# Axial attention block: the softmax product of the first six phases on GpSimd instead of VectorE

## What was changed

In the phases 0 to 5 VectorE stops after the reciprocal of the row sums. GpSimd does the product of the exponentials and the reciprocals for step g + 1, once in each step, and signals `prob_made` in VectorE's place. In GpSimd's list the product stands behind `columns_lo` (k = 0 and 2) and `rows_lo(2q + 1, 1)` (k = 1), and ahead of `rows_lo(2q + 2, 0)` (k = 3) and the work on the MLP weights. The product of the very first step (g = 0), and those from the phase 6 on, stay on VectorE.

```diff
-            def softmax_c(g):
+            def softmax_c(g, whole=True):
                 dve.wait_ge(exped, g + 1)
                 nc.vector.tensor_reduce(row_sum[:, :], expd[:, :].rearrange("p (n j) -> p n j", j=L), AX_X,
                                         ALU.add).then_inc(summed, 1)
@@
                 nc.vector.reciprocal(row_rec[:, :], row_sum[:, :]).then_inc(inverted, 1)
+                if not whole:
+                    return
                 dve.wait_ge(inverted, g + 1)
@@
                     probs_lo(g)
                     if ahead:
-                        softmax_c(g + 1)
+                        softmax_c(g + 1, not isinstance(q, int) or q >= LAG)
@@
+            def product(g):
+                pool.wait_ge(inverted, g + 1)
+                pool.wait_ge(pt_done, g)
+                nc.gpsimd.tensor_tensor(prob[:, :, 0:L], expd[:, :].rearrange("p (n j) -> p n j", j=L),
+                                        row_rec[:, :].unsqueeze(2).to_broadcast([QR, 8, L]),
+                                        ALU.mult).then_inc(prob_made, 1)
+
             def phase(q, later, c=None):
@@
                     if c is not None and k >= 2:
                         split_hidden(c, k)
+                    if isinstance(q, int) and q < LAG:
+                        product(4 * q + k + 1)
                     if later and k == 3:
                         rows_lo(2 * q + 2, 0)
```

## What the kernel has to compute

```python
def _mha(x, qw, qb, kw, kb, vw, vb, pw, pb, rel):
    q = _conv1x1(qw, qb, x).transpose(0, 2, 1, 3).reshape(Bx, Hx, NH, HD, Wx)   # NH = 4, HD = 128, Wx = 56
    k = ...                                                                    # k and v alike
    att = jnp.einsum('bhndi,bhndj->bhnij', q, k) * HD ** (-0.5)
    att = jax.nn.softmax(att + bias[None, None], axis=-1)
    out = jnp.einsum('bhnij,bhndj->bhnid', att, v)
    return _conv1x1(pw, pb, out) + x

ax, ay = jnp.split(x, 2, axis=1)
ax = _mha(ax, ..., rel_x)
ay = _mha(ay.transpose(0, 1, 3, 2), ..., rel_y).transpose(0, 1, 3, 2)
net = _conv1x1(cp_w, cp_b, jnp.concatenate([ax, ay], axis=1)) * ls1[None] + x
h = jax.nn.gelu(_conv1x1(m1_w, m1_b, net), approximate=False)
return _conv1x1(m2_w, m2_b, h) * ls2[None] + net
```

## Where the time went without the edit

| | before |
|---|---|
| time, median of 3 | 1866.67 us (1864.14 to 1870.12) |
| profiled execution | 1867.22 us, span 1865.4 us |
| PE (TensorE matmul) busy | 1822.5 us, 98% |
| DVE (VectorE) busy | 1674.8 us, 90% |
| ACT (ScalarE) busy | 1283.1 us, 69% |
| POOL (GpSimd) busy | 691.2 us, 37% |
| `prob` product on DVE, whole kernel | 224 times, 1061 ns each |
| `x_lo` on POOL, same number of columns | 112 times, 1288 ns each |
| mean granted TensorE clock | 0.997 |

### Profiler output for the unedited kernel

How to read it: one execution, slowest core, us unless ns; L and a number is a source line. 1 busy time by engine, 2 the same in 40 slices (tenths; PEclk the granted TensorE clock), 3 DMA queues, 4 the chain that set the end, 5 groups by cost and what they waited for, 6 DMA issues and landing times.

```text
span 1865.4 us, 54544 instructions
## 1 busy us (share of the span) xinstructions
PE 1822.5 (98%) x18208; PEld 1657.8 (89%) x18208; DVE 1674.8 (90%) x2783; ACT 1283.1 (69%) x2508; POOL 691.2 (37%) x568
## 2 busy tenths in 40 slices
PE   7888999999999999999999999999999999999998
PEld 5677999999999999999999999999999999999877
DVE  6889999999999999999999999999999999999865
ACT  4767777777776777777777767776777777777631
POOL 1422433433333333333333333333333333333343
PEclk9999999999999999999999999999999999999999
DMA  4111112121211111111212121111111121212111
GB/s 131 41 31 41 61 51 69 49 69 49 69 44 59 54 59 59 59 59 49 69 49 69 49 67 43 62 55 59 59 59 59 49 69 49 69 46 67 38 60 50
DMA packets 54275, 107.26 MB, mean 58 GB/s; under 512 B 7632, under 2 KB 27088, under 8 KB 54224
## 3 DMA queue, kind: packets, MB, share of 16 engines
q1 hardware_dynamic: 54080, 106.56, 18.1%
q10 hardware_dynamic: 144, 0.02, 0.0%
HBM read 80.86 MB, written 25.69 MB: 57 GB/s over the span
## 4 chain that ended last, share of the span: by engine, by line
PE 92%; DVE 3%; issue 2%; DMA 1%; POOL 1%; ACT 1%; SPq 0%; DVEq 0%; ACTq 0%
PE ps_score L405 11%; PE ps_mlp L366 11%; PE ps_mlp L364 11%; PE ps_mlp L365 11%; PE ps_z L437 10%; PE ps_un L364 10%; PE ps_un L366 10%; PE ps_un L365 10%; PE ps_pt L416 6%; DVE z_lo L854 1%; DVE score L811 1%; DVE row_max L816 1%; PE ps_z L364 0%; DVE hid_hi L905 0%; ACT u L634 0%
## 5 line engine op out<-in xcount | busy, mean ns | idle before, releaser
L1032 POOL TENSOR_TENSOR xt_lo<-xt,xt_hi 128x512 fp32r<-128x512 f32 x112 | 144.1, 1287 | 439.9 <-ACT xt_hi L646 439.9
L634 ACT ACTIVATE u<-ps_un,u_bias 128x448 f32<-128x448 f32 x448 | 266.6, 634 | 27.6 <-PE ps_un L366 22.5
L854 DVE TENSOR_TENSOR z_lo<-ps_z,z_hi 128x448 fp32r<-128x448 f32 x448 | 256.9, 615 | 0.2 <-ACT z_hi L666 0.2
L364 PE MATMUL ps_un<-z_hi,o_lo 128*128 128x224 f32 x896 | 245.6, 274 | 9.6 <-DVE z_lo L854 7.9
L666 ACT ACTIVATE z_hi<-ps_z 128x448 fp32r<-128x448 f32 x448 | 220.5, 544 | 37.9 <-PE ps_z L437 33.9
L365 PE MATMUL ps_un<-z_lo,o_hi 128*128 128x224 f32 x896 | 245.9, 274 | 0.0
L366 PE MATMUL ps_un<-z_hi,o_hi 128*128 128x224 f32 x896 | 245.7, 274 | 0.0
L839 DVE TENSOR_TENSOR prob<-expd,row_rec 120x448 f32<-120x448 f32 x224 | 237.6, 1061 | 7.7
L1027 POOL TENSOR_TENSOR x_lo<-xs,x_hi 128x448 fp32r<-128x448 f32 x112 | 144.3, 1288 | 268.5 <-DVE x_hi L805 235.5
L405 PE MATMUL ps_score<-xs,u 128*56 128x56 f32 x7168 | 233.6, 218 | 0.3 <-issue 0.3
L405 PEld LDWEIGHTS ps_score<-xs,u 128*56 128x56 f32 x7168 | 204.4, 132 | 26.0 <-issue 0.7
(11 more groups left out here) (152 smaller groups left out, 4932.7 us busy)
## 6 DMA issues: line engine op xcount, KB each, us to landing
xs<-xseq SPq DMA_DIRECT2D x112, 224.0 KB, 2.7
xt<-xtok SPq DMA_DIRECT2D x224, 112.0 KB
x_tail<-xtail SPq DMA_DIRECT2D x53, 448.0 KB, 3.3
out<-net SPq DMA_DIRECT2D x53, 448.0 KB, 2.5
xs<-xtail SPq DMA_DIRECT2D x3, 448.0 KB, 3.9
out<-u SPq DMA_DIRECT2D x3, 448.0 KB, 2.7
ay<-wq SPq DMA_DIRECT2D x2, 256.0 KB, 4.1
ay<-wk SPq DMA_DIRECT2D x2, 256.0 KB, 5.0
```

The costliest lines, as they stand in the source:

```text
L364: mm(ps, w_lo, a_hi, start=first, stop=False)
L634: nc.scalar.activation(u[:, hs, :, h, :], ps_un[bk][:, 0:BLK].rearrange("p (s i) -> p s i", i=L), ACT.Identity, bias=u_bias[:, br, h:h + 1 ...
L854: nc.vector.tensor_tensor(weighed(z_lo, buf, k, sq), weighed_ps(sq), weighed(z_hi, buf, k, sq).bitcast(F32), ALU.subtract).then_inc(made, 1)
```

## Timing with the edit

About level: a run takes 0.38% more time than it did.

The changed kernel takes 1873.02 us (1870.98 to 1876.19, 5 runs) against 1865.47 us (5 runs) before: ratio 1.0038, 95% interval 1.0021 to 1.0055.

A forecast was written before the change was run, and what follows sets the result against it. TensorE was taken to bound the kernel. 4.75 us at k = 2 plus 0.5 us at k = 0 and 1, a little less for relieved contention, gave +4.8 us, 1871.5 us, range 1866.5 to 1877 us.

The forecast's parts named there:

- the likeliest class: Whole kernel: a time within 0.3% of the kernel before, chance 0.52; slower by over 0.3% had 0.42.
- the term for k = 2: Phases 1 to 5: the product behind x_lo delays transposes and next query by 0.95 us each, 4.75 us.
- the term for k = 0 and 1: Product behind x_lo or xt_lo just about meets the transposes; 0.1 us a phase allowed, 0.5 us.
- contention: GpSimd and VectorE hold each other up less, taking about 0.4 us off the sum.
- VectorE's saving: First six phases: taking the product from VectorE shortens nothing, only lengthens its wait for scores, 0.53 us at k = 2.
- the end of the product: Step k = 2 on GpSimd: x_lo until about 146.9, then 1.15 us of product, ending at 148.05.
- the strongest way to a faster kernel: Phases 0 to 2: relief of VectorE's differences, about 1 us a phase, gives 1864 us; faster by over 0.3%: 0.06.

## Afterwards

### Why the prediction was right, and where its sum was off

The prediction gave 1871.5 us, 4.8 us over the 1866.67 us known of the kernel before, and the kernel took 1873.02 us against 1865.47 us: +7.6 us, ratio 1.0038 (1.0021 to 1.0055), and +6.5 us in a second set of runs. The range held and so did the direction, but the likeliest class (within 0.3%, given 0.52) was missed by a little: the ratio lies over 0.3%, with 0.3% inside its interval. The nearness of the sum is in part luck: the term for k = 2 was 4.75 us and the steps show about 2.5 us, the term for k = 0 and 1 was 0.5 us and the steps show about 2.8 us, contention included.

**The main cause of the outcome: the product comes too late because of its place in GpSimd's list.** In the changed kernel TensorE waits 14.0 us for it from 28 to 180 us, where before it waited 0.2 us. With the product put ahead of the low parts `x_lo` and `xt_lo`, and no other line altered, the wait is 1.0 us and the time 1867.8 us against 1873.7 us for the changed kernel and 1867.1 us for the kernel before in the same set: 5.8 of the 6.5 us go away by the order alone. Part of this may work through contention, as with the earlier product four of the five differences that met the MLP weight work are shorter; moving that work away by itself, with the product still late, gave back only 1.4 us, which can't be told from none.

**Right: VectorE's saving is worth nothing.** The prediction said that taking the product from VectorE only lengthens its wait for scores. That wait went from 12.2 to 31.6 us between 60 and 180 us, and with both troubles removed (product first, MLP weight work moved away from VectorE's differences) the kernel took 1865.8 us, ratio 0.9995 (0.9983 to 1.0006): no gain beyond the interval.

**Right in mechanism, twice too large: k = 2.** The prediction reckoned that at k = 2 the product, behind `x_lo` in GpSimd's list, makes TensorE's transposes and the next query late, and let the step after it grow by 0.95 us in five phases, 4.75 us. It grew by 0.45 to 0.61 us in the four phases that can be compared. The term that was mis-sized is the end of the product, counted from the `score` addition before it: forecast 7.12 us (148.05 less 140.93), measured 6.68 us (150.29 less 143.61). Half of the difference is the product itself, 0.94 us where 1.15 us was borrowed from `x_lo`; the rest is `x_lo` starting and ending a little earlier than assumed. With only the k = 2 product on GpSimd the kernel took 3.7 us more than before (1.5 to 6.2 us), and with the order put right at k = 2 alone about 2.8 us of the loss went away; the growth of the steps, five times 0.5 us, is 2.5 us.

**Wrong: k = 0 and 1 were all but left out.** The prediction allowed 0.1 us a phase for them, 0.5 us. The kernel with the order put right only at k = 2 still took 1871.0 us, 3.8 us over the kernel before. In phases 3 to 5 the steps k = 1 and 2 together grew by 0.00 to 0.15 us a phase, as allowed; the miss is in phases 1 and 2, where three steps grew by 0.82, 0.88 and 0.91 us. The step of the argument that failed is that the product "just about meets the transposes". It holds only with the start of `x_lo` at k = 0 in the old trace. In the changed kernel `x_lo` itself comes later there, by a loop through the DMA queue: at k = 3 the product now stands ahead of `xt_lo`; SyncE waits for `xt_lo` before it issues the next rows, and the next columns stand behind them in its list; so `x_hi`, `x_lo` and the product of k = 0 come later in turn. The timeline of the changed kernel at the turn from phase 0 to 1, all engines:

```profile
52.12 0.94 POOL L1095 TENSOR_TENSOR prob<-expd,row_rec 120x448 f32<-120x448 f32 x1 [4.00 <-DVE row_rec L835]
...
53.01 1.28 POOL L1034 TENSOR_TENSOR xt_lo<-xt,xt_hi 128x512 fp32r<-128x512 f32 x1
...
54.37 0.75 SPq L275 DMA_DIRECT2D xt<-xtok  x2
...
55.20 0.35 SPq L269 DMA_DIRECT2D xs<-xseq  x1
...
57.77 0.58 ACT L640 ACTIVATE x_hi<-xs 128x448 fp32r<-128x448 f32 x1 [1.66 <-DMA xs<-xseq]
...
58.43 1.15 POOL L1029 TENSOR_TENSOR x_lo<-xs,x_hi 128x448 fp32r<-128x448 f32 x1 [4.13 <-ACT x_hi L640]
...
59.53 0.95 POOL L1095 TENSOR_TENSOR prob<-expd,row_rec 120x448 f32<-120x448 f32 x1
...
60.42 1.30 POOL L1042 TENSOR_TENSOR ax<-ax,net 128x512 f32<-128x512 f32 x1
...
60.53 0.63 PE L416 MATMUL ps_pt<-ident,prob 120*128 120x120 f32 x4 [1.15 <-POOL prob L1095]
...
60.74 1.45 DVE L823 TENSOR_TENSOR below<-score,row_max 120x448 f32<-120x448 f32 x1
```

The columns were issued at 52.55 us before and `x_lo` began at 55.73, 2.97 us ahead of the next `score` addition; here it begins 1.00 us ahead of it (58.43 against 59.43). ScalarE's wait for the columns is 8.7 us from 28 to 180 us, against 2.8 us before. This chain is read from the trace; no run took the DMA wait away by itself. It is also not the whole of it: with the MLP weight work alone moved off VectorE's differences, and the products as late as in the changed kernel, the steps of 6.93 and 6.71 us took 5.81 and 5.86 us, and only the first of the three stayed, at 6.81 us. Two of the three need the contention of the next paragraph as well. With the product first everywhere the wait is still there (10.3 us) and costs almost nothing, since only `x_lo` hangs on it and not `prob`.

**Wrong in sign: the contention.** The prediction took off about 0.4 us because VectorE and GpSimd would hold each other up less, and named that relief as the strongest way to a faster kernel. The fence shows the other side, in its rows of `ax` and `below`: the product shifts the MLP weight work, which here starts 0.99 us behind the `score` addition where it started 1.86 us ahead of it before (58.70 less 56.84). It now runs into VectorE's difference, which ends at 62.19, 0.47 us after GpSimd's multiplication ends at 61.72; a free one takes 0.62 us. So it is with the next difference, which starts at 67.36 and takes 1.76 us; GpSimd's multiplication ends at 68.64, 0.48 us before it. The Trainium skill, "SBUF — State Buffer", section "SBUF: two separate sides", says that the SBUF ports which GpSimd and a VectorE instruction with two SBUF inputs share are locked for a whole instruction, and that the loser blocks. This trace agrees in the main, in these two cases: the difference got hardly anywhere until GpSimd had ended, though it ended 0.14 or 0.15 us sooner after that than a whole free one would. In phases 1 and 2 together the five differences took 7.98 us after and 6.89 us before, as one of 2.77 us shrank to 1.05 us. Keeping the weight work away from them gave 1.4 us with the product late and 2.0 us with the product first (1867.8 to 1865.8 us); the intervals of each pair overlap, so contention is seen in the steps and not proved in the total.

**The clock was not it.** If less work of TensorE had cost it its clock, the long steps would stand at a lowered one. But in a second profile of the changed kernel the granted clock is 1.00 over all of 30 to 240 us and the steps of 6.4 to 6.9 us are there. The mean granted clock over the runs is 0.997 for both kernels.

### What to carry to other kernels

Work that is moved to an idler engine gets the place in that engine's list as its new limit: compare its end there, behind what it is queued behind, with the time at which its reader wants it, and put the result that the busiest engine waits for first. What it pushes back has readers too, down to the loads that wait for a buffer, so read the new starts from the chain and not from the old trace. If the engine that is relieved already waits for another one, the best case is no change.

### What was not expected of the hardware

The product took 0.94 us on GpSimd (0.930 to 0.949 over 24 of them) with one operand repeated from 8 values for each partition, while `x_lo`, as many columns from two full operands on 128 partitions instead of 120, took 1.13 to 1.16 us beside it. With the product first, GpSimd works on it while VectorE casts `x_hi`, and the cast can take three times as long. In the kernel with the product first and the weight work moved away, a cast that started 0.02 us after the product took 1.17 us; alone it takes 0.35 to 0.39 us. Another, 0.15 us after the product, took 1.03 us, and one that met the MLP weight work 1.43 us:

```profile
147.10 0.94 POOL L1095 TENSOR_TENSOR prob<-expd,row_rec 120x448 f32<-120x448 f32 x1 [3.60 <-DVE row_rec L835]
147.12 1.17 DVE L805 CAST x_hi<-xs 128x448 fp32r<-128x448 f32 x1
```

Stretches of granted clock at 0.50, the 1.2 GHz level, are found in each execution in the first 200 us, at places that differ between executions even of one kernel: the changed kernel has one at 186 to 188 us in one execution and one at 20 to 26 us in the other. The kernel before has it from 34 to 36 and from 96 to 98 us, the one with the product first from 40 to 44 and from 74 to 76 us. TensorE had been nearly idle shortly ahead of 96 and of 74 us (busy for 0.27 us from 92 to 94 us, and for 0.00 us from 70 to 72 us). But in the changed kernel it was busy for 0.15 us from 96 to 98 us, and the clock stayed at 1.00:

```profile
96.00:98.00 2.00, 0.15 (x2) 0.00 (x0) 2.00 (x5) 1.17 (x3) 0.00 (x0) 1.00 0.00 0
98.00:100.00 2.00, 1.90 (x44) 1.68 (x44) 0.78 (x3) 0.94 (x2) 1.11 (x1) 1.00 0.03 8
```

The step from 180.44 to 188.62 us, which the lowered clock met in the changed kernel, took 8.18 us; the same step took 6.78 us in the kernel before and 7.08 us in the second profile of the changed kernel, both at 1.00. What sets where it falls was not tried.
